# Attention over edges: destination masks as two tensor_scalar operations, and the first group's exponentials read from PSUM

## The chip, the cores and the metric

The kernel runs on one core of a Trainium2 chip. The time is the device time of one execution in microseconds (us), taken as the median of several runs. The engines are named as in the profile: PE (TensorE, matrix products; PEld is its loading of weights), DVE (VectorE), ACT (ScalarE), POOL (GpSimd), SP (SyncE, which only starts transfers here).

## The reference

The network has four blocks on 6250 nodes with 256 features, each added to its input: a graph sum over 200000 edges with two linear layers, a mixture of eight experts, a graph attention, and a second mixture. The change lies in the third, the attention:

```python
ft = jnp.einsum('nd,hdo->hno', features, W_fc)
a1 = jnp.einsum('hno,hoa->hna', ft, W_al)
a2 = jnp.einsum('hno,hoa->hna', ft, W_ar)
def head(ft_h, a1_h, a2_h, Wr_h):
    z = jax.nn.leaky_relu(a1_h[dst, 0] + a2_h[src, 0], NEG_SLOPE)
    e = _segment_softmax(z, dst, N)[:, None]
    accum = jax.ops.segment_sum(e * ft_h[src], dst, num_segments=N)
    return jax.nn.relu(accum + features @ Wr_h)
```

There are four heads of 64 features. The edges are sorted by destination, `dst`.

## The kernel before

The nodes are held in 49 blocks of 128. `attend` walks through the sorted edges in 832 steps; a step takes up to 256 edges that end in one block, as two groups of 128 edges (`G = 2`). Each partition holds one edge of each group. The steps run in 52 rounds of 16 (`ASLOTS`), and a table tells each step its first edge and its block.

In a step, in the order of the data:

- SP loads the step's pairs of source and destination into `cols`, one edge to a partition, and the destinations once more into `rows`, spread over all partitions.
- POOL starts two indirect transfers (line 2014, one for each group), here called gathers. Each fetches 128 source rows into `gathered`: 256 features and 8 score terms. POOL waits for `cols` and for the sum of the step 16 before.
- DVE makes two masks (`make_masks`). `to_edge` (line 2038) has a one where the edge of a column ends in the node of a partition; it is one tensor_scalar that compares 256 destinations with one node number for each partition. `is_dst` (line 2042) is the same the other way round: DVE first takes the block's first node from the two destinations of each partition (`dst_in`, line 2033, a tensor_scalar on 128x2), and then compares the 128 lane numbers, read twice, with `dst_in` by one tensor_tensor of 128x256. All of these operands lie in SBUF.
- PE brings the destination's score terms to the edges with `to_edge` (`expand`, line 2112, into `node_ps` in PSUM).
- DVE adds them to the gathered terms (`make_terms`, line 2051) and takes the leaky ReLU (`make_scores`, line 2059).
- ACT takes the exponentials of both groups, 128x8, into columns 256 to 259 of `gathered` (line 2088), and multiplies the second group's features by them, one head at a time (line 2095).
- DVE multiplies the first group's 256 features by them (`weigh`, line 2066), a tensor_tensor with both inputs in `gathered`, that is, in SBUF.
- PE sums features and exponentials by destination with `is_dst` (`total`, line 2123, into `sums_ps`), and DVE adds the sums to the block's row of `acc` (`add`, line 2075; one input in PSUM, one in SBUF).

Every engine has its own queue of instructions. `pipeline` writes them out with a lag for each part: in DVE's queue, the masks of step u are followed by the terms of step u-2, the weighting of u-3, the scores of u-2 and the addition of u-5. ACT takes the exponentials of a step and then weighs the step before. Semaphores (`scores_ready`, `p_ready`, `lot0_ready`, `lot1_ready`, `masks_ready`, `summed`, `added`) tie the engines together. At the end of a round DVE and PE load the next 16 block numbers into registers (`Blocks.load`).

The destinations that `cols` holds are written to memory once, ahead of all this, by `load_and_sort` (lines 489 and 524), as integers.

## Time and profile before

| | us |
|---|---|
| median of 3 runs (5567.70 to 5573.14) | 5572.46 |
| profiled execution, its own time | 5564.5 |
| its span | 5562.6 |
| ahead of the first graph sum's stretch (0 to 550) | 550 |
| graph sum and first mixture (550 to 2948) | 2398 |
| attention, the edge steps (2948 to 5109) | 2161 |
| rest of the attention and second mixture (5109 to 5562) | 453 |

In the span POOL is busy for 61%, PE for 71%, DVE for 62% and ACT for 37%. These shares are means over stretches with different limits, so they say little of one stretch. In the timeline, each line has the start, the duration, the engine, the line of the kernel, the operation and its operands; in brackets stands the idle time of the engine ahead of it and what ended it. DVE starts an instruction before the one ahead has quite ended, so the pace is read from start to start.

### The profile page before, as it was taken

The page shows a single profiled execution, that of the slowest core. Times are in us where ns is not written, and L with a number is a line of the kernel's source. Part 1 is how long each engine was busy: PE and PEld are TensorE (multiplying, and loading weights), DVE is VectorE, ACT ScalarE, POOL GpSimd, SP SyncE. Part 2 cuts the span into 40 slices and gives each one's busy share as a digit, 9 for nine tenths or more (in the row PEclk, how much of TensorE's full clock was granted, in tenths as well). Part 3 has the DMA queues.
Part 4 walks back from the last instruction along what each step waited for, and adds up shares of the span by engine and source line. Part 5 has one row for each costly group of instructions (what it writes and reads, how often), then busy time and mean ns, then how long its engine had stood idle before and what let it go on. Part 6 is the DMA issues. An engine that isn't in the chain of part 4 may idle for free. (4 is left out here: it accounts for less than half of the span.)

```text
span 5562.6 us, 98941 instructions
## 1 busy us (share of the span) xinstructions
PE 3968.6 (71%) x20393; PEld 3225.5 (58%) x20394; DVE 3463.7 (62%) x10606; ACT 2066.5 (37%) x5999; POOL 3413.4 (61%) x3407
## 2 busy tenths in 40 slices
PE   0113666788888878789785777777777777775598
PEld 0112224666666766667674666666666666664498
DVE  8995334556655655557455666666666666666576
ACT  2210002333243433334353444444444444443454
POOL 0213776777777777777206777777777777777200
PEclk9555558999899998989897777777777777776799
DMA  2102555666666666667415766766666666665100
GB/s 77 40 30 74 157 156 161 183 179 195 187 184 191 188 188 176 196 174 208 86 49 153 181 162 157 157 155 157 155 156 156 156 158 156 156 157 130 39 20 27
DMA packets 550122, 788.18 MB, mean 142 GB/s; under 512 B 198948, under 2 KB 415371, under 8 KB 549703
## 3 DMA queue, kind: packets, MB, share of 16 engines
q0 software_dynamic: 186624, 552.67, 36.8%
q1 hardware_dynamic: 363204, 232.08, 17.2%
q8 instruction: 124, 2.03, 0.2%
q14 instruction: 170, 1.39, 0.1%
HBM read 739.22 MB, written 38.76 MB: 140 GB/s over the span
## 5 line engine op out<-in xcount | busy, mean ns | idle before, releaser
L1018 POOL DMA_INDIRECT near_rows<-xn_dram,first_nodes x1660 | 1631.8, 983 | 552.5 <-issue 375.3
L2014 POOL DMA_INDIRECT att_gathered<-rows_dram,att_cols x1664 | 1646.1, 989 | 523.7 <-issue 415.8
L2123 PE MATMUL att_sums_ps<-att_gathered,att_is_dst 128*128 128x260 f32 x3328 | 1290.3, 526 | 332.8 <-ACT att_gathered L2095 313.4
L2123 PEld LDWEIGHTS att_sums_ps<-att_gathered,att_is_dst 128*128 128x128 f32 x3328 | 770.3, 256 | 465.5 <-DVE att_is_dst L2042 329.5
L2095 ACT ACTIVATE att_gathered<-att_gathered 128x64 f32<-128x64 f32 x3328 | 872.1, 332 | 0.0
L2112 PEld LDWEIGHTS att_node_ps<-keep_node,att_to_edge 128*128 128x128 f32 x3328 | 659.2, 248 | 324.5 <-issue 236.8
L1034 PE MATMUL mix_near_ps<-near_rows,near_is_src 128*128 128x256 bf16 x4230 | 655.2, 284 | 230.9 <-DMA near_rows<-xn_dram,first_nodes 163.2
L2112 PE MATMUL att_node_ps<-keep_node,att_to_edge 128*128 x3328 | 544.5, 273 | 207.2 <-DVE att_to_edge L2038 207.2
L1079 DVE TENSOR_TENSOR first_acc<-mix_near_ps,first_acc 128x256 f32 x705 | 297.5, 422 | 528.9 <-PE mix_near_ps L1034 454.5
L1034 PEld LDWEIGHTS mix_near_ps<-near_rows,near_is_src 128*128 128x128 bf16 x4230 | 361.5, 101 | 454.2 <-issue 258.0
L1583 ACT ACTIVATE mix_hidden<-mix_wide,w_bn 128x448 f32<-128x448 f32 x448 | 324.1, 723 | 808.3 <-PE mix_wide L1428 804.4
L2088 ACT ACTIVATE att_gathered<-att_scores 128x8 f32<-128x8 f32 x832 | 173.6, 209 | 1194.0 <-DVE att_scores L2059 1185.4
L2075 DVE TENSOR_TENSOR keep_acc<-att_sums_ps,keep_acc 128x260 f32 x832 | 351.0, 422 | 140.8 <-PE att_sums_ps L2123 140.6
L1711 DVE TENSOR_TENSOR mix_h_low<-mix_hidden,mix_h_high 128x448 fp32r<-128x448 f32 x448 | 278.8, 622 | 145.1 <-ACT mix_h_high L1588 131.9
L2033 DVE TENSOR_SCALAR att_dst_in<-att_cols,keep_block_base 128x2 f32<-128x2 int32 x832 | 190.0, 228 | 281.9 <-issue 281.9
L1051 DVE TENSOR_TENSOR near_is_src<-keep_lane,first_local 128x256 bf16<-128x256 bf16 x830 | 347.6, 419 | 6.2 <-PEq L134 3.3
L2051 DVE TENSOR_TENSOR att_terms<-att_node_ps,att_gathered 128x16 f32<-128x16 f32 x832 | 140.7, 169 | 336.4 <-DMA att_gathered<-rows_dram,att_cols 320.8
L2042 DVE TENSOR_TENSOR att_is_dst<-keep_lane,att_dst_in 128x256 f32<-128x256 f32 x832 | 345.2, 415 | 0.0
L2066 DVE TENSOR_TENSOR att_gathered<-att_gathered 128x256 f32<-128x256 f32 x832 | 344.9, 415 | 0.2 <-issue 0.2
L2038 DVE TENSOR_SCALAR att_to_edge<-att_rows,keep_node_id 128x256 f32<-128x256 int32 x832 | 315.6, 379 | 4.1
L428 PE MATMUL prep_turn_ps<-keep_ident,prep_keys 128*128 128x128 f32 x286 | 65.1, 415 | 343.4 <-DVE prep_keys L586 324.7
L1034 PE MATMUL near_sums_ps<-near_rows,near_is_src 128*128 128x256 bf16 x750 | 189.2, 392 | 121.1 <-DMA near_rows<-xn_dram,first_nodes 75.5
(325 smaller groups left out, 6869.4 us busy)
## 6 DMA issues: line engine op xcount, KB each, us to landing
att_rows<-dst_list SPq DMA_DIRECT2D x832, 128.0 KB
mix_weights<-in_L_ffn_W SPq DMA_DIRECT2D x112, 256.0 KB
att_gathered<-rows_dram,att_cols POOLq DMA_INDIRECT x1664, 2.8
near_rows<-xn_dram,first_nodes POOLq DMA_INDIRECT x1660
mix_weights<-in_L_ffn_Wo SPq DMA_DIRECT2D x56, 256.0 KB
att_cols<-pair_list SPq DMA_DIRECT2D x832, 2.0 KB
xn_dram<-prep_parts SPq DMA_DIRECT2D x7, 1344.0 KB
rows_dram<-mix_rows SPq DMA_DIRECT2D x49, 132.0 KB
```

Of the source, the lines that this page charges most:

```text
L1018: pool.indirect_dma_start(out=near.rows[:, t % RING, :], out_offset=None, in_=keep.xn_dram[:, :], in_offset=bass.IndirectOffsetOnAxis(ap=k ...
L1034: last = pe.matmul(sums_ps[at // 2 % 2][:, 0:D], near.is_src[:, at % NEAR_MASKS, :], near.rows[:, at % RING, n * D:(n + 1) * D], start=(d ...
L1051: dve.tensor_tensor(near.is_src[:, slot:slot + 2, :], spread(keep.lane16[:, :].rearrange("p (d c) -> p d c", d=1), every), spread(keep.loc ...
L1583: act.activation(hidden[:, m, here], wide[t % 2][:, 0:HALF], ACT.Relu, bias=keep.bn[:, 2 * n + 1, cols + m:cols + m + 1], scale=keep.bn[:, ...
L2014: pool.indirect_dma_start(out=gathered[:, u, g, :], out_offset=None, in_=keep.rows_dram[:, :], in_offset=bass.IndirectOffsetOnAxis(ap=cols ...
L2038: dve.tensor_scalar(to_edge[:, m, :, :], rows[:, m, :].rearrange("p (q g) -> p g q", g=G), keep.node_id[:, blocks[u]], None, ALU.is_equal) ...
L2042: dve.tensor_tensor(is_dst[:, m, :, :], spread(keep.lane[:, :].rearrange("p (g n) -> p g n", g=1), every), spread(dst_in[:, u, :].rearrang ...
L2066: dve.tensor_tensor(row, row, spread(gathered[:, at, 0, D:ROW].rearrange("p (h o) -> p h o", o=1), [P, HEADS, DO]), ALU.mult).then_inc(lot ...
L2075: dve.tensor_tensor(here, sums_ps[u % TILES][:, 0:ROW].rearrange("p (b d) -> p b d", b=1), here, ALU.add).then_inc(added, 1)
L2095: last = act.activation(row, row, ACT.Copy, scale=gathered[:, at, 1, D + h:D + h + 1])
L2112: last = pe.matmul(node_ps[u % TILES][:, g * 2 * HEADS:(g + 1) * 2 * HEADS], to_edge[:, u % MASKS, g, :], keep.node[:, blocks[u], :].rearr ...
L2123: last = pe.matmul(sums_ps[u % TILES][:, 0:ROW], is_dst[:, u % MASKS, g, :], gathered[:, u % ASLOTS, g, 0:ROW], start=(g == 0), stop=(g == ...
```

## The change

`is_dst` is no longer made from `dst_in`. Instead, two tensor_scalar operations (new line 2039), one for each group, add the block's first node to the lane numbers and compare the result with the destination itself; both per-partition operands (the block's first node and the destination) are read from SBUF as floats. For this, the destinations in the list of pairs are written as floats (lines 489 and 524). `dst_in` and its semaphore are gone.

ACT takes the exponentials of the first group a second time, 128x4, into free columns of `node_ps` in PSUM (new line 2086), ahead of those of both groups (new line 2087). The weighting (new line 2063) takes its factors from there and so has one input in SBUF and one in PSUM. It waits for the new semaphore `p0_ready`; ACT's new instruction waits for the weighting of four steps before.

```diff
--- before.py
+++ after.py
@@ -486,7 +486,7 @@
                 dve.memset(x[:, NB - 1, :], 0.0).then_inc(x_pad, 1)
                 seq.done(dve.memset(eps[:, :], 1e-5))
                 dve.memset(padding[:, 0, :], NOWHERE).then_inc(pads_ready, 1)
-                dve.memset(padding[:, 1:3, :].rearrange("p a (b t) -> p (a b) t", t=2)[:, :, 1], NOWHERE).then_inc(pads_ready, 1)
+                dve.memset(padding[:, 1:3, :].rearrange("p a (b t) -> p (a b) t", t=2)[:, :, 1].bitcast(F32), float(NOWHERE)).then_inc(pads_ready, 1)
 
                 dve.wait_ge(made, 2)
                 then(dve.tensor_scalar(odd[:, :], odd[:, :], 1, None, ALU.bitwise_and))
@@ -521,7 +521,7 @@
                     then(dve.tensor_scalar(row_of[:, :], row_ps[0:NB + 1, 0:1], float(ER - 1), None, ALU.min))
                     dve.tensor_copy(row_index[:, :], row_of[:, :]).then_inc(row_ready, 1)
                     dve.tensor_copy(pairs[:, :, 0], edges[:, 0, :]).then_inc(pairs_ready, 1)
-                    dve.tensor_copy(pairs[:, :, 1], edges[:, 1, :]).then_inc(pairs_ready, 1)
+                    dve.tensor_copy(pairs[:, :, 1].bitcast(F32), edges[:, 1, :]).then_inc(pairs_ready, 1)
 
                 def norm_scales():
 
@@ -1911,7 +1911,6 @@
         s = Scope(nc, ctx, "att")
         cols = s.sb("cols", [P, ASLOTS, G, 2], I32)
         rows = s.sb("rows", [P, MASKS, STEP], I32)
-        dst_in = s.sb("dst_in", [P, ASLOTS, G])
         is_dst = s.sb("is_dst", [P, MASKS, G, P])
         to_edge = s.sb("to_edge", [P, MASKS, G, P])
         gathered = s.sb("gathered", [P, ASLOTS, G, GROW])
@@ -1923,6 +1922,7 @@
         node_ps = [s.ps(f"node_ps{u}", [P, 512]) for u in range(TILES)]
         sums_ps = [s.ps(f"sums_ps{u}", [P, 512]) for u in range(TILES)]
         acc = keep.xn
+        p_ps = [node_ps[u][:, P:P + HEADS] for u in range(TILES)]
 
         tables_in = s.sem("tables_in")
         x_in = s.sem("x_in")
@@ -1934,12 +1934,12 @@
         terms_ready = s.sem("terms_ready")
         scores_ready = s.sem("scores_ready")
         p_ready = s.sem("p_ready")
+        p0_ready = s.sem("p0_ready")
         lot0_ready = s.sem("lot0_ready")
         lot1_ready = s.sem("lot1_ready")
         summed = s.sem("summed")
         added = s.sem("added")
         zeroed = s.sem("zeroed")
-        order = s.sem("order")
         turn = s.sem("turn")
 
         def upto(i, u):
@@ -2019,29 +2019,26 @@
 
             @block.vector
             def _(dve):
-                every = [P, G, P]
                 dve.wait_ge(tables_in, 32)
                 dve.sem_inc(added, TILES)
+                dve.sem_inc(lot0_ready, TILES)
                 dve.memset(acc[:, :, :], 0.0).then_inc(zeroed, 1)
                 dve.wait_ge(zeroed, 1)
                 blocks = Blocks(dve, "att_dve", 5)
 
                 def make_masks(i, u):
                     m = u % MASKS
-
-                    dve.wait_ge(cols_in[u], slot_use(i, u) * 16)
-                    dve.tensor_scalar(dst_in[:, u, :], cols[:, u, :, 1], keep.block_base[:, blocks[u]],
-                                      None, ALU.subtract).then_inc(order, 1)
 
                     dve.wait_ge(rows_in[m], slot_use(i, u, MASKS) * 16)
                     dve.wait_ge(summed, upto(i, u + ASLOTS - MASKS))
                     dve.tensor_scalar(to_edge[:, m, :, :], rows[:, m, :].rearrange("p (q g) -> p g q", g=G),
                                       keep.node_id[:, blocks[u]], None, ALU.is_equal).then_inc(masks_ready, 1)
 
-                    dve.wait_ge(order, upto(i, u))
-                    dve.tensor_tensor(is_dst[:, m, :, :], spread(keep.lane[:, :].rearrange("p (g n) -> p g n", g=1), every),
-                                      spread(dst_in[:, u, :].rearrange("p (g n) -> p g n", n=1), every),
-                                      ALU.is_equal).then_inc(masks_ready, 1)
+                    dve.wait_ge(cols_in[u], slot_use(i, u) * 16)
+                    for g in range(G):
+                        last = dve.tensor_scalar(is_dst[:, m, g, :], keep.lane[:, :], keep.block_base[:, blocks[u]],
+                                                 cols[:, u, g, 1:2].bitcast(F32), ALU.add, ALU.is_equal)
+                    last.then_inc(masks_ready, 1)
 
                 def make_terms(i, u):
 
@@ -2061,9 +2058,9 @@
 
                 def weigh(i, u):
                     at = u % ASLOTS
-                    dve.wait_ge(p_ready, upto(i, u))
+                    dve.wait_ge(p0_ready, upto(i, u))
                     row = gathered[:, at, 0, 0:D].rearrange("p (h o) -> p h o", h=HEADS)
-                    dve.tensor_tensor(row, row, spread(gathered[:, at, 0, D:ROW].rearrange("p (h o) -> p h o", o=1), [P, HEADS, DO]),
+                    dve.tensor_tensor(row, row, spread(p_ps[u % TILES].rearrange("p (h o) -> p h o", o=1), [P, HEADS, DO]),
                                       ALU.mult).then_inc(lot0_ready, 1)
 
                 def add(i, u):
@@ -2085,6 +2082,8 @@
                 def exponentials(i, u):
                     at = u % ASLOTS
                     act.wait_ge(scores_ready, upto(i, u))
+                    act.wait_ge(lot0_ready, upto(i, u))
+                    act.activation(p_ps[u % TILES], scores[:, at, 0, :], ACT.Exp).then_inc(p0_ready, 1)
                     act.activation(gathered[:, at, :, D:ROW], scores[:, at, :, :], ACT.Exp).then_inc(p_ready, 1)
 
                 def weigh(i, u):
@@ -2115,7 +2114,7 @@
 
                 def total(i, u):
                     pe.wait_ge(masks_ready, 2 * upto(i, u))
-                    pe.wait_ge(lot0_ready, upto(i, u))
+                    pe.wait_ge(lot0_ready, upto(i, u) + TILES)
                     pe.wait_ge(lot1_ready, upto(i, u))
 
                     pe.wait_ge(added, upto(i, u))
```

DVE's queue around the masks, in the steady rounds. Before, from the scores of one step to the weighting in the next (`att_sums_ps` is what `total` has summed, `keep_acc` is `acc`):

```order
L2059 SCALAR_TENSOR_TENSOR att_scores<-att_terms 128x8
L2075 ISA
L2075 TENSOR_TENSOR keep_acc<-att_sums_ps,keep_acc 128x260
L2033 ISA
L2033 TENSOR_SCALAR att_dst_in<-att_cols,keep_block_base 128x2
L2038 REGISTER_ALU
L2038 TENSOR_SCALAR att_to_edge<-att_rows,keep_node_id 128x256
L2041 REGISTER_ALU
L2042 TENSOR_TENSOR att_is_dst<-keep_lane,att_dst_in 128x256
L2051 TENSOR_TENSOR att_terms<-att_node_ps,att_gathered 128x16
L2066 TENSOR_TENSOR att_gathered<-att_gathered 128x256
```

The same place now:

```order
L2056 SCALAR_TENSOR_TENSOR att_scores<-att_terms 128x8
L2072 ISA
L2072 TENSOR_TENSOR keep_acc<-att_sums_ps,keep_acc 128x260
L2034 ISA
L2034 TENSOR_SCALAR att_to_edge<-att_rows,keep_node_id 128x256
L2039 REGISTER_ALU
L2039 TENSOR_SCALAR att_is_dst<-keep_lane,keep_block_base,att_cols 128x128 x2
L2046 REGISTER_ALU
L2048 TENSOR_TENSOR att_terms<-att_node_ps,att_gathered 128x16
L2063 TENSOR_TENSOR att_gathered<-att_gathered,att_node_ps 128x256
```

A small tensor_scalar ahead of `to_edge` is gone, one tensor_tensor has become two tensor_scalar behind it, and the weighting reads a second tensor, in PSUM; nothing else has changed its place.

In ACT's queue the new instruction stands ahead of the exponentials that all the rest of ACT's step reads. The queues of POOL, PE and SP have the same instructions in the same order.

## Rows read from the trace of the kernel before

**Rows 1.** table by stretches: us, busy us (instructions), PEclk, DMA share, GB/s

```profile
2948.00:5109.00 2161.00, 1642.12 (x6656) 1392.10 (x6656) 1398.01 (x5824) 968.10 (x4160) 1646.13 (x1664) 0.73 0.68 158
```

**Rows 2.** tile view, the gathers: duration in ns, min/median/max

```profile
L2014 POOL DMA_INDIRECT att_gathered<-rows_dram,att_cols x1664: 942/946/1427, 2948.8 to 5100.6; - x185
```

**Rows 3.** groups by line, attention stretch: busy us, mean ns | idle before, releasers

```profile
L2014 POOL DMA_INDIRECT att_gathered<-rows_dram,att_cols x1664 | 1646.1, 989 | 523.7 <-issue 415.8 <-DMA att_cols<-pair_list 66.8 <-PE att_sums_ps L2123 40.8
L2042 DVE TENSOR_TENSOR att_is_dst<-keep_lane,att_dst_in 128x256 f32<-128x256 f32 x832 | 345.2, 415 | 0.0
L2066 DVE TENSOR_TENSOR att_gathered<-att_gathered 128x256 f32<-128x256 f32 x832 | 344.9, 415 | 0.2 <-issue 0.2
L2038 DVE TENSOR_SCALAR att_to_edge<-att_rows,keep_node_id 128x256 f32<-128x256 int32 x832 | 315.6, 379 | 4.1
L2088 ACT ACTIVATE att_gathered<-att_scores 128x8 f32<-128x8 f32 x832 | 173.6, 209 | 1194.0 <-DVE att_scores L2059 1185.4 <-issue 8.4
L2051 DVE TENSOR_TENSOR att_terms<-att_node_ps,att_gathered 128x16 f32<-128x16 f32 x832 | 140.7, 169 | 336.4 <-DMA att_gathered<-rows_dram,att_cols 320.8 <-PE att_node_ps L2112 14.0
```

**Rows 4.** waits in the attention stretch, POOL: us, times, longest us

```profile
POOL att_gathered L2014 <- issue: 415.8, 1365, 0.3
POOL att_gathered L2014 <- DMA att_cols<-pair_list: 66.8, 164, 17.1
POOL att_gathered L2014 <- PE att_sums_ps L2123: 40.8, 134, 0.3
```

**Rows 5.** timeline (start us, us): a weighting just ahead of a gather

```profile
3846.14 0.41 DVE L2066 TENSOR_TENSOR att_gathered<-att_gathered 128x256 f32<-128x256 f32 x1
3846.20 1.17 POOL L2014 DMA_INDIRECT att_gathered<-rows_dram,att_cols  x1 [0.30 <-issue]
```

**Rows 6.** timeline: an addition just ahead of a gather

```profile
3834.42 0.43 DVE L2075 TENSOR_TENSOR keep_acc<-att_sums_ps,keep_acc 128x260 f32 x1 [0.94 <-PE att_sums_ps L2123]
3834.53 0.95 POOL L2014 DMA_INDIRECT att_gathered<-rows_dram,att_cols  x1 [0.30 <-PE att_sums_ps L2123]
```

**Rows 7.** timeline: the masks of a step and a gather

```profile
3898.49 0.22 DVE L2033 TENSOR_SCALAR att_dst_in<-att_cols,keep_block_base 128x2 f32<-128x2 int32 x1
3898.61 0.35 DVE L2038 TENSOR_SCALAR att_to_edge<-att_rows,keep_node_id 128x256 f32<-128x256 int32 x1
3898.69 1.43 POOL L2014 DMA_INDIRECT att_gathered<-rows_dram,att_cols  x1 [0.30 <-issue]
3898.88 0.42 DVE L2042 TENSOR_TENSOR att_is_dst<-keep_lane,att_dst_in 128x256 f32<-128x256 f32 x1
```

**Rows 8.** timeline: first and last gather let in behind a to_edge

```profile
3039.47 0.35 DVE L2038 TENSOR_SCALAR att_to_edge<-att_rows,keep_node_id 128x256 f32<-128x256 int32 x1
3039.57 1.07 POOL L2014 DMA_INDIRECT att_gathered<-rows_dram,att_cols  x1 [0.30 <-issue]
...
5032.74 0.35 DVE L2038 TENSOR_SCALAR att_to_edge<-att_rows,keep_node_id 128x256 f32<-128x256 int32 x1
5032.87 1.03 POOL L2014 DMA_INDIRECT att_gathered<-rows_dram,att_cols  x1 [0.30 <-DMA att_cols<-pair_list]
```

**Rows 9.** timeline: a to_edge in mid-gather, and one in its later part

```profile
3825.66 0.95 POOL L2014 DMA_INDIRECT att_gathered<-rows_dram,att_cols  x1 [0.30 <-issue]
3825.97 0.35 DVE L2038 TENSOR_SCALAR att_to_edge<-att_rows,keep_node_id 128x256 f32<-128x256 int32 x1
...
3839.62 0.97 POOL L2014 DMA_INDIRECT att_gathered<-rows_dram,att_cols  x1 [0.30 <-issue]
3840.22 0.48 DVE L2038 TENSOR_SCALAR att_to_edge<-att_rows,keep_node_id 128x256 f32<-128x256 int32 x1
```

**Rows 10.** timeline, DVE: seven equal tensor_scalar, two per-partition operands each

```profile
2139.16 2.35 DVE L1706 TENSOR_SCALAR mix_rows<-mix_x_next,mix_aggr,mix_rstd 128x256 f32<-128x256 f32 x7
```

**Rows 11.** groups by line, whole run, DVE: copying the destinations

```profile
L524 DVE COPY prep_pairs<-prep_edges 125x1600 int32<-125x1600 int32 x1 | 1.0, 979 | 0.0
```

**Rows 12.** table by stretches of 8 us: PE at its lower clock

```profile
4016.00:4024.00 8.00, 8.00 (x26) 6.84 (x27) 4.95 (x22) 3.49 (x15) 6.17 (x7) 0.50 0.67 156
```

## The prediction

> **What bounds the kernel now.** I read the table by stretches first, since the change touches the attention's edge steps alone: 2161 us, in which PE is busy for 1642, DVE for 1398, ACT for 968 and POOL for 1646 [rows 1]. That names no limit yet, for no engine is full. The tile view of the gathers does: 1664 of them run from 2948.8 to 5100.6, that is, from end to end of the stretch [rows 2], two to a step, at 2151.8 / 831.5 = 2.59 us a step. The groups by line give POOL 1646.1 us of gathers and 523.7 of idle time ahead of them, together 2170, which is the whole stretch [rows 3]. The waits say what that idle time is: 1365 times 0.3 us put down to POOL's own issuing, and 0.3 us at the longest behind PE [rows 4]; only the 17.1 us behind the first load are a real wait. So POOL never waits for anybody in the steady state. It takes a gather, pauses 0.305 us (415.8 / 1365), takes the next. It bounds the stretch, and DVE waits for it: 320.8 us ahead of the terms are spent on gathers that haven't landed [rows 3].
>
> What can shorten the stretch is then only the length of a gather. The median is 946 ns, the shortest 942, the longest 1427 [rows 2], and the mean 989 [rows 3]. The excess over the median, 1664 x 0.043 = **72 us**, is the most that any edit on DVE or ACT can give back.
>
> **Where the excess comes from.** Here the timeline has to be read, DVE beside POOL. A weighting starts at 3846.14, a gather at 3846.20; the gather takes 1.17, 0.22 too much, so it was kept out until 0.28 behind the weighting's start [rows 5]. An addition of the same size starts 0.11 ahead of a gather, and the gather takes its 0.95 [rows 6]. The one has both inputs in SBUF, the other one in PSUM. The masks do the same as the weighting: with `to_edge` at 3898.61 and `is_dst` at 3898.88, a gather from 3898.69 takes 1.43, which is `is_dst`'s start plus 0.29 [rows 7]. Behind a `to_edge` alone, the release comes 0.21 to 0.22 after its start [rows 8]. Of the 33 gathers in the stretch that start 0.10 to 0.17 us behind a `to_edge`, 27 were let in between the two masks (the first and the last of the 33 are shown [rows 8]), and 6 had to wait for `is_dst` too; a share of 0.18.
>
> So three instructions of a step can keep a gather out, for L = 0.29 (weighting), 0.29 (`is_dst`) and 0.22 us (`to_edge`). If gathers come at any time of the step alike, each costs L squared / 2 x 1664 / 2.59, that is 642 x L squared / 2: 27.0, 27.0 and 15.5 us. The gathers that miss the gap behind `to_edge` (0.22 x 642 = 141, of which 0.18) wait 0.29 more: 7.4. Sum 77, against 72 measured. I scale by 0.93.
>
> **The change, part by part.** *The weighting* reads its factors from PSUM and becomes an instruction of the addition's kind, which kept nothing out [rows 6]: minus 27.0. Its length stays about that of the addition, 0.43 [rows 6] against a mean of 415 ns [rows 3].
>
> *`is_dst`* turns from one tensor_tensor into two tensor_scalar of 128 elements: minus 27.0, plus twice the hold of such an operation, which the trace does not have. `to_edge` is its nearest relative, a tensor_scalar of 256 elements that holds for 0.22. From `dst_in` to `to_edge` it is 0.12 from start to start, from there to `is_dst` 0.27 [rows 7], so 128 elements fewer take some 0.07 off: 0.15 if the second per-partition operand adds nothing. With two such operands, seven operations take 2.35 us [rows 10]; less the last one's 0.41 that is 0.32 apart, 0.05 more than `to_edge`. So at most some 0.21. I take 0.18, the middle: 10.4 us each.
>
> *The chain* is now `to_edge`, first half, second half, each about 0.26 behind the last (0.32 less 0.07). Of 141 gathers that meet `to_edge` and 0.18 x 642 = 116 that meet the first half, the share of 0.18 misses the gap and waits 0.26 more: 6.6 and 5.4.
>
> Sum after: 15.5 + 10.4 + 10.4 + 6.6 + 5.4 = 48.3, times 0.93 = 45 us, against 72. The gain is **27 us**; with holds of 0.15 and no gap missed it is 44, with 0.21 it is 19. If neither mask nor weighting held anything, it would be 72.
>
> *DVE's own time* grows: `dst_in` and `is_dst` took 0.12 and about 0.33 from start to start, the halves take 0.26 each, 0.07 more a step. That is hidden by the wait for gathers (320.8 / 832 = 0.39 a step) [rows 3]; uncovered it would cost 832 x 0.07 = 58 us. *ACT* gets one more small instruction, at 209 ns like the exponentials [rows 3] 174 us in all, beside 1194 us of idle time ahead of those. The exponentials and four weighings stand behind it in ACT's queue, and PE's sum waits for these, up to 0.2 us later; DVE adds that sum only two steps on, and POOL needs it 16 steps on. Uncovered it is 174 us. Its wait for the weighting four steps back is long over. The writing of the destinations as floats changes an instruction that runs once, of 0.98 us [rows 11]; I count nothing, a microsecond at most either way. No transfer moves.
>
> The profiled execution's own time is 5564.5, so it would come to 5537.5. It lies 8.0 under the median of the runs; taken off the median, the forecast is 5572.46 - 27 = **5545**.
>
> **A rule against the change.** A `to_edge` that starts 0.31 us into a gather leaves both at their length (0.35 and 0.95); another, 0.60 in, takes 0.48 [rows 9]. So the later part of a gather makes a tensor_scalar wait, but a tensor_scalar does not visibly make that part wait. The Trainium skill, page "SBUF — State Buffer", section "Who interferes with whom", says otherwise: there, a tensor_scalar that reads one tensor through two ports takes the read and the write port that VectorE shares with GpSimd for its whole length, while a tensor_tensor with two SBUF inputs only stands in the way of GpSimd's reads. By it the change swaps the milder obstacle for the harder one, and GpSimd's descriptors would be kept from being written as well. By the rule, the sum would be that of the fourth rival below; by the rows, the 27 us stand.
>
> **The rivals.**
> - *The three masks close up* (slower). If gathers never get in between, each that meets the chain waits for its end: 36.3 + 141 x 0.52 + 116 x 0.26 = 140, times 0.93 = 130 us against 72, so 58 more: 5630. For it: the one long delay [rows 7]. Against it: 27 of 33 [rows 8]. It decides from a share of missed gaps of about a half, where the excess reaches 72. Chance 0.09.
> - *Another engine takes over* (no change). At PE's lower clock (a granted 0.50, 1.2 GHz) PE fills 8 us with 26 products [rows 12], at 8 to a step 3.25 steps, 2.46 us a step. The new pace of POOL is (2152 - 27) / 832 = 2.55. That is near, and ACT's later sums push the same way. Against it, the mean clock is 0.73 and PE has 24% of the stretch idle [rows 1]. The time stays at 5572. Chance 0.19.
> - *The halves hold nothing*, because with two per-partition operands they take one element at a time through one input. Then only `to_edge` is left, 15.5 x 0.93 = 14, and the gain is 57: 5515. Against it: the pace of 0.32 [rows 10] is too fast for 256 elements at `is_dst`'s rate and a fixed part as long as `dst_in`'s. Chance 0.13.
> - *Each gather can be stopped at a second point*, its later part, by the three tensor_scalar. That adds their 45 us once more: 90 against 72, 18 slower: 5590. Against it: the `to_edge` in mid-gather [rows 9], and the 72 us that are explained without it. Chance 0.07.
>
> **How the numbers follow.** The forecast, some 19 to 44 us faster, has 0.52. A measurement of this kernel tells a change from none at about 0.2%, 11 us. Faster by more: 0.52 + 0.13 = 0.65. Within: 0.19. Slower: 0.09 + 0.07 = 0.16. The range goes from 5506, beyond the third rival, to 5588, beyond no change and short of the two slower cases, which with the far end of the gains are the 2 in 10 left out.
>
> **What would show it.** The mean gather should fall from 989 to about 973 ns (946 + 45 us / 1664), the pauses between gathers stay at 0.30, the weighting no longer stand beside a long gather, and long gathers be found at the masks alone. A step's pace should be 2.55. A mean gather above 989 would show the first or the fourth rival, the length of the single delay telling which; POOL waiting for PE or for `cols` by more than 0.3 would show the second. The prediction is wrong if the excess stays although the weighting is out of it, or if POOL no longer bounds the stretch.

## The result and the profile after

The changed kernel takes 5510.98 us (median of 4 runs, 5498.25 to 5513.70), the kernel before 5572.8 beside it (5567.70 to 5575.10): a ratio of 0.9884 [0.9872, 0.9896], 62 us or 1.2% faster. The forecast was 5545. The direction held, the gain is more than twice the forecast 27 us, and the time lies inside the range.

The page of the changed kernel gives the span, and for each engine its busy us, share and instructions:

```profile
span 5496.5 us, 100606 instructions
PE 3948.2 (72%) x20393; PEld 3212.0 (58%) x20394; DVE 3490.1 (63%) x10606; ACT 2144.3 (39%) x6831; POOL 3349.9 (61%) x3407
```

The attention stretch in the table by stretches (us; busy us and instructions of PE, PEld, DVE, ACT, POOL; PEclk, DMA share, GB/s) answers to [rows 1]:

```profile
2948.00:5045.00 2097.00, 1624.67 (x6656) 1380.64 (x6656) 1423.55 (x5825) 1047.10 (x4992) 1583.29 (x1664) 0.74 0.72 163
```

It is 64 us shorter (2161 to 2097), and POOL's busy time in it fell by 63 (1646 to 1583). DVE is busy for 26 us more and ACT for 79 more, in less time. So the whole gain lies in the gathers. Their tile view (ns, shortest/median/longest) answers to [rows 2]:

```profile
L2014 POOL DMA_INDIRECT att_gathered<-rows_dram,att_cols x1664: 942/946/1190, 2947.7 to 5037.0; - x185
```

Shortest and median are the same to the nanosecond, and only the long end has gone, from 1427 to 1190. A step takes (5037.0 - 2947.7) / 831.5 = 2.51 us, where it took 2.59 and 2.55 was forecast. The groups by line of the stretch (busy us, mean ns | idle before, releasers) answer to [rows 3]:

```profile
L2014 POOL DMA_INDIRECT att_gathered<-rows_dram,att_cols x1664 | 1583.6, 952 | 524.0 <-issue 410.4 <-DMA att_cols<-pair_list 79.1 <-PE att_sums_ps L2122 34.5
...
L2039 DVE TENSOR_SCALAR att_is_dst<-keep_lane,keep_block_base,att_cols 128x128 f32<-128x128 f32 x1664 | 503.4, 352 | 0.0
L2063 DVE TENSOR_TENSOR att_gathered<-att_gathered,att_node_ps 128x256 f32<-128x256 f32 x832 | 339.1, 408 | 0.0
L2034 DVE TENSOR_SCALAR att_to_edge<-att_rows,keep_node_id 128x256 f32<-128x256 int32 x832 | 310.9, 374 | 287.3 <-issue 287.1
...
L2048 DVE TENSOR_TENSOR att_terms<-att_node_ps,att_gathered 128x16 f32<-128x16 f32 x832 | 140.2, 169 | 256.0 <-DMA att_gathered<-rows_dram,att_cols 244.8 <-PE att_node_ps L2111 9.9
```

The mean gather fell from 989 to 952 ns, so the excess over the median, 1646.1 - 1664 x 0.946 = 72 us before, is now 1583.6 - 1574.1 = 9.5. The idle time ahead of the gathers has not moved (523.7 and 524.0). The waits of POOL (us, times, longest us), to be set beside [rows 4]:

```profile
POOL att_gathered L2014 <- issue: 410.4, 1347, 0.3
...
POOL att_gathered L2014 <- DMA att_cols<-pair_list: 79.1, 204, 17.3
...
POOL att_gathered L2014 <- PE att_sums_ps L2122: 34.5, 113, 0.3
```

A pause is still 410.4 / 1347 = 0.305 us, and apart from the first load's 17.3 nothing longer stands there. POOL bounds the stretch as before. DVE still waits 244.8 us for gathers ahead of the terms.

Which instruction keeps a gather out, and for how long, is read from the timeline of the changed kernel (start us, us). The hold of an instruction is here the stretch of time behind its start in which a gather that starts has to wait; the gather is then longer by its wait.

```profile
3728.28 0.41 DVE L2063 TENSOR_TENSOR att_gathered<-att_gathered,att_node_ps 128x256 f32<-128x256 f32 x1
3728.47 0.95 POOL L2014 DMA_INDIRECT att_gathered<-rows_dram,att_cols  x1 [0.30 <-issue]
...
3738.39 0.34 DVE L2034 TENSOR_SCALAR att_to_edge<-att_rows,keep_node_id 128x256 f32<-128x256 int32 x1
3738.52 1.03 POOL L2014 DMA_INDIRECT att_gathered<-rows_dram,att_cols  x1 [0.30 <-issue]
...
3769.85 0.38 DVE L2039 TENSOR_SCALAR att_is_dst<-keep_lane,keep_block_base,att_cols 128x128 f32<-128x128 f32 x1
3769.97 0.95 POOL L2014 DMA_INDIRECT att_gathered<-rows_dram,att_cols  x1 [0.30 <-issue]
...
3783.70 0.36 DVE L2034 TENSOR_SCALAR att_to_edge<-att_rows,keep_node_id 128x256 f32<-128x256 int32 x1
3783.74 0.94 POOL L2014 DMA_INDIRECT att_gathered<-rows_dram,att_cols  x1 [0.30 <-issue]
...
3891.16 0.33 DVE L2039 TENSOR_SCALAR att_is_dst<-keep_lane,keep_block_base,att_cols 128x128 f32<-128x128 f32 x1
3891.34 0.98 POOL L2014 DMA_INDIRECT att_gathered<-rows_dram,att_cols  x1 [0.30 <-issue]
```

- The weighting, now with one input in PSUM, keeps nothing out: 135 gathers start 0.05 to 0.25 us behind one (the first at 2967.95, the last at 5021.99), and take 0.946 in the mean. Before, 186 did, with a mean of 1.066.
- A gather 0.13 behind a `to_edge` starts its work at about 3738.52 + 1.03 - 0.946, that is 0.21 to 0.22 behind the `to_edge`. But one that starts 0.04 behind it takes its 0.94. Fifteen gathers start 0.02 to 0.07 behind a `to_edge`, with a mean of 0.946 and none over 0.95. So the hold is not there from the instruction's start: it runs from about 0.08 to 0.22, **0.14 us long**.
- A half keeps nothing out for its first 0.12 us (24 gathers that start 0.04 to 0.12 behind it, mean 0.946); of the 48 that start 0.16 to 0.20 behind, the mean is 0.976 and the longest 1.00. The hold is from about 0.13 to 0.21, **0.08 us**.
- The gap behind `to_edge` is no longer missed: 69 gathers start 0.10 to 0.17 us behind one, and the longest takes 1.06, where 6 of 33 took over 1.3 before.

The kernel before shows the same beginning of the hold of `to_edge`, in a gather 0.04 behind one that takes its 0.95; 20 gathers start 0.02 to 0.06 behind a `to_edge` there, with a mean of 0.945:

```profile
3206.38 0.37 DVE L2038 TENSOR_SCALAR att_to_edge<-att_rows,keep_node_id 128x256 f32<-128x256 int32 x1
3206.42 0.95 POOL L2014 DMA_INDIRECT att_gathered<-rows_dram,att_cols  x1 [0.30 <-issue]
```

Every gather of a trace can also be put down to the instruction behind whose start it is let in. By this count the 72 us of before are 45 at `is_dst`, 23 at the weighting and 3 at `to_edge`; the 9.5 us now are 8 at `to_edge` and 2 at the halves.

Of the long gathers before, 91 take 1.23 to 1.26 us. Nearly all of them start 0.01 to 0.03 us ahead of an `is_dst`, which keeps them out all the same; of the 122 gathers that start there, 89 take over 1.2 us. And 40 of the 91 follow directly on another of them, as here:

```profile
3060.18 1.25 POOL L2014 DMA_INDIRECT att_gathered<-rows_dram,att_cols  x1 [0.30 <-issue]
3060.20 0.42 DVE L2042 TENSOR_TENSOR att_is_dst<-keep_lane,att_dst_in 128x256 f32<-128x256 f32 x1
...
3061.74 1.25 POOL L2014 DMA_INDIRECT att_gathered<-rows_dram,att_cols  x1 [0.31 <-issue]
3061.76 0.41 DVE L2042 TENSOR_TENSOR att_is_dst<-keep_lane,att_dst_in 128x256 f32<-128x256 f32 x1
```

A gather that was kept out and its pause take 1.25 + 0.305 us, and DVE's step takes 1.56 there, where it waits for nothing; so the next gather meets the next `is_dst` at the same place. This is a reading of the trace; no run tried it by itself.

### The profile page after: what moved, and what is told of

It is laid out like the page before. It is cut to its first block and busy times, and to the rows that moved or that the text cites. A ratio compares the mean times of both kernels' runs of the same rounds, so it can differ in the third digit from the quotient of the medians.

```text
span 5496.5 us, 100606 instructions
## 1 busy us (share of the span) xinstructions
PE 3948.2 (72%) x20393; PEld 3212.0 (58%) x20394; DVE 3490.1 (63%) x10606; ACT 2144.3 (39%) x6831; POOL 3349.9 (61%) x3407
## 5 line engine op out<-in xcount | busy, mean ns | idle before, releaser
L2014 POOL DMA_INDIRECT att_gathered<-rows_dram,att_cols x1664 | 1583.6, 952 | 524.0 <-issue 410.4
L2122 PE MATMUL att_sums_ps<-att_gathered,att_is_dst 128*128 128x260 f32 x3328 | 1273.5, 520 | 296.4 <-issue 158.1
L2086 ACT ACTIVATE att_node_ps<-att_scores 128x4 f32<-128x4 f32 x832 | 147.4, 177 | 1052.7 <-DVE att_scores L2056 1032.7
L2039 DVE TENSOR_SCALAR att_is_dst<-keep_lane,keep_block_base,att_cols 128x128 f32<-128x128 f32 x1664 | 503.4, 352 | 0.0
L2063 DVE TENSOR_TENSOR att_gathered<-att_gathered,att_node_ps 128x256 f32<-128x256 f32 x832 | 339.1, 408 | 0.0
L2048 DVE TENSOR_TENSOR att_terms<-att_node_ps,att_gathered 128x16 f32<-128x16 f32 x832 | 140.2, 169 | 256.0 <-DMA att_gathered<-rows_dram,att_cols 244.8
L1588 ACT CAST mix_h_high<-mix_hidden 128x448 fp32r<-128x448 f32 x448 | 253.7, 566 | 50.8
```

Source lines behind the costliest of these rows:

```text
L2014: pool.indirect_dma_start(out=gathered[:, u, g, :], out_offset=None, in_=keep.rows_dram[:, :], in_offset=bass.IndirectOffsetOnAxis(ap=cols ...
L2039: last = dve.tensor_scalar(is_dst[:, m, g, :], keep.lane[:, :], keep.block_base[:, blocks[u]], cols[:, u, g, 1:2].bitcast(F32), ALU.add, A ...
L2063: dve.tensor_tensor(row, row, spread(p_ps[u % TILES].rearrange("p (h o) -> p h o", o=1), [P, HEADS, DO]), ALU.mult).then_inc(lot0_ready, 1)
L2122: last = pe.matmul(sums_ps[u % TILES][:, 0:ROW], is_dst[:, u % MASKS, g, :], gathered[:, u % ASLOTS, g, 0:ROW], start=(g == 0), stop=(g == ...
```

## The experiments

Two theories stand against each other. **A**: long gathers come nearly all from the two tensor_tensor with both inputs in SBUF (`is_dst` and the weighting); a tensor_scalar holds only for the short times just read. **B**: the holds stand as the prediction has them (0.22 for `to_edge`, 0.18 for a half), and the larger gain came from elsewhere. A third, **C** in the texts below, is that something else in the change brings the gain, such as the dropped `dst_in` or ACT's new order. Each row below is that of the gathers from the groups by line of the attention stretch; "excess" is its busy time less 1574.1 us.

### Each half of the change alone

The weighting alone, on the kernel before (the buffers and the wait of PE's sum as in the change):

```diff
-                    dve.wait_ge(p_ready, upto(i, u))
+                    dve.wait_ge(p0_ready, upto(i, u))
...
-                    dve.tensor_tensor(row, row, spread(gathered[:, at, 0, D:ROW]...
+                    dve.tensor_tensor(row, row, spread(p_ps[u % TILES]...
...
+                    act.wait_ge(lot0_ready, upto(i, u))
+                    act.activation(p_ps[u % TILES], scores[:, at, 0, :], ACT.Exp).then_inc(p0_ready, 1)
```

> Only the weighting reads its factors from PSUM; the masks are those of before. Theory A (a tensor_scalar keeps a gather out only while it streams, some 0.14 us for to_edge and 0.08 for a half, and a gather that it has kept out is let in behind it; a tensor_tensor with two SBUF inputs keeps it out for 0.26 and also closes the gap behind to_edge): the mean gather falls from 989 to about 968 to 973 ns, the time by 27 to 35 us. Theory B (the sum on record): the weighting's 25 us go, 974 ns. Theory C (the gain comes from elsewhere, such as the dropped dst_in or ACT's new order): the mean gather stays at 989 and the time within 11 us.

Measured: 5527.20 us against 5553.89 of the kernel before on that chip, 0.9949 [0.9932, 0.9966]. The gathers, and from the timeline one just behind an `is_dst`:

```profile
L2016 POOL DMA_INDIRECT att_gathered<-rows_dram,att_cols x1664 | 1609.8, 967 | 524.1 <-issue 407.9 <-DMA att_cols<-pair_list 79.3 <-PE att_sums_ps L2128 36.9
```

```profile
3708.11 0.42 DVE L2045 TENSOR_TENSOR att_is_dst<-keep_lane,att_dst_in 128x256 f32<-128x256 f32 x1
3708.18 1.17 POOL L2016 DMA_INDIRECT att_gathered<-rows_dram,att_cols  x1 [0.30 <-issue]
```

The masks alone are the change without those lines:

```diff
-                    dve.tensor_tensor(row, row, spread(p_ps[u % TILES]...
+                    dve.tensor_tensor(row, row, spread(gathered[:, at, 0, D:ROW]...
...
-                    act.activation(p_ps[u % TILES], scores[:, at, 0, :], ACT.Exp).then_inc(p0_ready, 1)
```

> Only is_dst is made by two tensor_scalar; the weighting reads SBUF as before. Theory A: the weighting's 22 to 30 us of excess stay and the masks cost about 10, mean gather 965 to 970 ns, the time falls by 32 to 40 us. Theory B: weighting 25 and masks 45 us, 70 together, mean 988 ns, no change in time (within 5 us). Theory C: a gain like that of the whole change, 62 us, if the dropped dst_in is what counts.

Measured: 5534.85, 0.9965 [0.9952, 0.9977], 19 us faster; A gave 32 to 40 us and B no change. The gathers, and one just behind a weighting:

```profile
L2012 POOL DMA_INDIRECT att_gathered<-rows_dram,att_cols x1664 | 1614.1, 970 | 523.7 <-issue 414.3 <-DMA att_cols<-pair_list 72.9 <-PE att_sums_ps L2117 36.6
```

```profile
3703.48 0.41 DVE L2060 TENSOR_TENSOR att_gathered<-att_gathered 128x256 f32<-128x256 f32 x1
3703.57 1.14 POOL L2012 DMA_INDIRECT att_gathered<-rows_dram,att_cols  x1 [0.30 <-issue]
```

What follows: the weighting alone takes 36 us off the gathers (1646.1 to 1609.8), the masks alone 32 (to 1614.1), together 68, where the whole change takes 62.5. The two halves add up, nearly, in the gathers. In time they don't: 27 and 19 us are 46, where the whole change took 62 on its chip. The sums of gathers are set against a profile of another chip here (the kernel before was not profiled on this one), and a second profile of before, further down, has 6 us less; how much of the difference this explains is open. By the prediction the masks would have given 2 (27.0 + 15.5 + 7.4 against 48.3): this is where B falls. In each kernel the tensor_tensor that is left over still makes long gathers, 1.17 and 1.14 in the rows. Put down as above, the excess is 30 us at `is_dst` with the weighting changed (45 before), and 31 us at the weighting with the masks changed (23 before): what the one costs depends on the other.

### Is it the operation, or where its inputs lie?

`is_dst` stays one tensor_tensor, but its second input is written to PSUM; `to_edge` goes behind it, and PE's expansion waits for both masks. So the order of the two masks changes as well; what decides is the gathers that start just behind `is_dst`. Then the same with the change's weighting.

```diff
+        dst_ps = [node_ps[u][:, 2 * P:2 * P + G] for u in range(TILES)]
...
-                    dve.tensor_scalar(dst_in[:, u, :], cols[:, u, :, 1], ...
+                    dve.tensor_scalar(dst_ps[u % TILES], cols[:, u, :, 1], ...
...
-                                      spread(dst_in[:, u, :].rearrange("p (g n) -> p g n", n=1), every),
+                                      spread(dst_ps[u % TILES].rearrange("p (g n) -> p g n", n=1), every),
...
-                    pe.wait_ge(masks_ready, 2 * upto(i, u) - 1)
+                    pe.wait_ge(masks_ready, 2 * upto(i, u))
```

> Kernel before, but dst_in is written to PSUM, so that is_dst is still one tensor_tensor of the same length, with one SBUF input; is_dst now comes ahead of to_edge and PE waits for both. Theory A: no hold by is_dst and no closed gap, the weighting (22 to 30) and to_edge (6) remain, mean gather 963 to 968 ns, the time falls by 35 to 44 us. Theory B: (27 + 15.5) x 0.93 = 40 us remain, mean 970 ns, 32 us faster. If what counts is the length of is_dst and not where its inputs lie, nothing changes.

> The same with the weighting reading PSUM too: only to_edge can keep a gather out. Theory A: 6 to 8 us of excess, mean gather 950 ns, the time falls by about 64 to 66 us, as much as by the change or a little more. Theory B: 15.5 x 0.93 = 14 us, mean 954 ns, 57 us. Theory C: less than the change.

Measured: with `is_dst` alone 5531.17, 0.9958 [0.9942, 0.9975]; with both 5498.92, 0.9898 [0.9881, 0.9914]. The gathers of the first, one behind its `is_dst`, and the gathers of the second:

```profile
L2014 POOL DMA_INDIRECT att_gathered<-rows_dram,att_cols x1664 | 1615.3, 971 | 523.9 <-issue 407.3 <-DMA att_cols<-pair_list 82.5 <-PE att_sums_ps L2123 34.1
```

```profile
3740.70 0.42 DVE L2038 TENSOR_TENSOR att_is_dst<-keep_lane,att_node_ps 128x256 f32<-128x256 f32 x1
3740.82 0.94 POOL L2014 DMA_INDIRECT att_gathered<-rows_dram,att_cols  x1 [0.30 <-issue]
```

```profile
L2016 POOL DMA_INDIRECT att_gathered<-rows_dram,att_cols x1664 | 1587.7, 954 | 523.9 <-issue 413.5 <-DMA att_cols<-pair_list 73.5 <-PE att_sums_ps L2128 36.9
```

What follows: the same operation on the same shape, 0.42 us long, keeps nothing out as soon as one input lies in PSUM (181 gathers start 0.05 to 0.25 behind such an `is_dst`, mean 0.946). The excess is 41 us, as with the masks alone (40), and with both in PSUM 13.6, near the change's 9.5. So the gain doesn't need the tensor_scalar form, and it doesn't come from a dropped `dst_in`, which is still computed here (theory C); it comes from having no tensor_tensor with two SBUF inputs beside the gathers. The sizes of A were missed. The time fell by 23 us with `is_dst` alone, where A gave 35 to 44 and B 32, and by 55 with both, where A gave 64 to 66 and B 57; the mean gathers of 971 and 954 are nearer to B's 970 and 954 than to A's 963 to 968 and 950. Of the 41 us, 38 are let in behind the weighting, for which A gave 22 to 30, and 2 behind `to_edge`, where B has 14. The 13.6 are more than the 6 to 8 that A gave, since 109 gathers in this order start 0.11 to 0.13 us behind a `to_edge`, in its hold; that hold is no longer than before, for 27 gathers start 0.02 to 0.06 behind a `to_edge` and take 0.946 in the mean. So the agreement with B's 14 says nothing for a hold of 0.22.

### One more operation of each kind, in the changed kernel

An operation of 128x256 into a tile that nothing reads is put ahead of the weighting, on a chip on which the change itself ran as well. First that run:

> The changed kernel itself, beside which the next three are read, on their chip. All theories: 1.0 to 1.2% faster than before, mean gather about 952 ns.

Measured: 5503.10 against 5558.73, 0.9900 [0.9883, 0.9916]; the mean gather is 951. Now the additions:

```diff
+                    lanes = spread(keep.lane[:, :].rearrange("p (g n) -> p g n", g=1), [P, 2, P])
+                    dve.tensor_tensor(spare[:, :, :], lanes, lanes, ALU.is_equal)
```

> The changed kernel with one more tensor_tensor of 128x256 in every step, ahead of the weighting, both inputs in SBUF (the lane numbers twice), into a tile that nobody reads. Theory A: a hold of 0.26 us comes back, 22 to 30 us of excess, mean gather 965 to 970 ns, and the time rises by that and by what DVE's 0.33 us a step are more than its wait of 0.29: 22 to 60 us over after_again. Theory B: 0.29, 25 us, 967 ns. If sharing SBUF has nothing to do with it, the gathers stay at 952.

```diff
+                    dve.tensor_tensor(spare..., row, spread(p_ps[u % TILES]..., [P, HEADS, DO]), ALU.mult)
```

> The changed kernel with one more tensor_tensor of 128x256 at the same place, of the same length, but with one input in PSUM (the first group's features times their factors, into a tile that nobody reads). Theories A and B: no hold, mean gather 951 to 953 ns; the time rises by DVE's own part alone, 0 to 35 us over after_again, and in any case by less than in more_sbuf. If DVE's time is what counts, both rise alike.

```diff
+                    dve.tensor_scalar(spare[:, :, :], lanes, keep.node_id[:, 0:1], None, ALU.is_equal)
```

> The changed kernel with one more tensor_scalar of 128x256 at the same place (the lane numbers compared with one per-partition number, into a tile that nobody reads): the disputed hold by itself, beside other work. Theory A: it keeps a gather out for 0.14 us, 6 to 8 us of excess more, mean gather 955 to 957 ns. Theory B: for 0.22 us, 15 us and more, mean 961 to 966 ns, and more where it closes up with the masks. Time 5 to 25 us over after_again.

Measured: two SBUF inputs 5538.05, 0.9959 [0.9945, 0.9973]; one in PSUM 5508.82, 0.9913 [0.9896, 0.9929]; tensor_scalar 5505.40, 0.9903 [0.9887, 0.9920]. Groups by line and a place in the timeline, for two SBUF inputs:

```profile
L2015 POOL DMA_INDIRECT att_gathered<-rows_dram,att_cols x1664 | 1618.1, 972 | 524.1 <-issue 386.3 <-DMA att_cols<-pair_list 90.3 <-PE att_sums_ps L2125 47.6
...
L2065 DVE TENSOR_TENSOR att_spare<-keep_lane 128x256 f32<-128x256 f32 x832 | 342.8, 412 | 0.0
```

```profile
3724.83 0.41 DVE L2065 TENSOR_TENSOR att_spare<-keep_lane 128x256 f32<-128x256 f32 x1
3724.97 1.10 POOL L2015 DMA_INDIRECT att_gathered<-rows_dram,att_cols  x1 [0.30 <-DMA att_cols<-pair_list]
```

For one input in PSUM:

```profile
L2015 POOL DMA_INDIRECT att_gathered<-rows_dram,att_cols x1664 | 1591.8, 957 | 523.8 <-issue 407.9 <-DMA att_cols<-pair_list 80.2 <-PE att_sums_ps L2125 35.6
...
L2064 DVE TENSOR_TENSOR att_spare<-att_gathered,att_node_ps 128x256 f32<-128x256 f32 x832 | 338.2, 406 | 0.0
```

```profile
3726.62 0.41 DVE L2064 TENSOR_TENSOR att_spare<-att_gathered,att_node_ps 128x256 f32<-128x256 f32 x1
3726.81 0.95 POOL L2015 DMA_INDIRECT att_gathered<-rows_dram,att_cols  x1 [0.30 <-issue]
```

For the tensor_scalar:

```profile
L2015 POOL DMA_INDIRECT att_gathered<-rows_dram,att_cols x1664 | 1584.4, 952 | 524.1 <-issue 407.5 <-DMA att_cols<-pair_list 83.5 <-PE att_sums_ps L2125 33.0
...
L2065 DVE TENSOR_SCALAR att_spare<-keep_lane,keep_node_id 128x256 f32<-128x256 f32 x832 | 298.4, 359 | 0.0
```

What follows: the first two put the same work on DVE (342.8 and 338.2 us), yet one costs 35 us of time with 36 us of longer gathers (1618.1 - 1582.5 of the change's own run there; A gave 22 to 30 of excess), the other 6 us with 9 us of gathers. DVE's own 340 us are thus hidden nearly whole, and it is the second SBUF input that costs. The tensor_scalar costs 2 us; A, which gave 955 to 957 ns, was too high, B with 961 to 966 far too high. The 957 of the PSUM form is a small miss of A: the spare itself keeps none out (203 gathers start 0.05 to 0.25 behind it, mean 0.945). The longer ones stand at the halves, where the gathers now start at other times. This row pair of the same run (`x2` are both halves of a step) shows one:

```profile
3055.20 0.59 DVE L2040 TENSOR_SCALAR att_is_dst<-keep_lane,keep_block_base,att_cols 128x128 f32<-128x128 f32 x2
3055.30 1.06 POOL L2015 DMA_INDIRECT att_gathered<-rows_dram,att_cols  x1 [0.30 <-DMA att_cols<-pair_list]
```

Of 77 gathers that start 0.08 to 0.12 behind a first half, 50 take over 1.0 us here, and none of 13 does in the change. So the hold of a half can begin earlier than the 0.13 read there; why it does so here is not known.

### The kernel before once more, and the same cure in the stage before

A second profile of the kernel before, to see how much its gathers vary:

> The kernel before, profiled on the chip of these runs, whose runs of before lie some 15 us under those that the prediction was made against. Theory A: the first 2948 us are as they were, and the mean gather lies below 989 ns by those 15 us, at about 978 to 984, because the gathers meet the holds at other phases. If the chip is faster as a whole, the mean gather is 989 and the other stretches are shorter.

Measured, in one profiled run of 5567.48:

```profile
L2014 POOL DMA_INDIRECT att_gathered<-rows_dram,att_cols x1664 | 1640.1, 986 | 524.0 <-issue 409.2 <-DMA att_cols<-pair_list 78.0 <-PE att_sums_ps L2123 36.9
```

The excess is 66 us, 6 less than in the first profile; A had given a mean of 978 to 984, a little too low. Differences of some 6 us between two profiles are therefore not read as effects here, where nothing else bears them out. (Over the chips used, single runs of the kernel before go from 5544 to 5575; each ratio is against the runs on its own chip.)

The graph sums of the earlier stage make a mask by a tensor_tensor with two SBUF inputs beside gathers too. On the change, two tensor_scalar in its place:

```diff
-    dve.tensor_tensor(near.is_src[:, slot:slot + 2, :], spread(keep.lane16...), spread(keep.local[:, both]...), ALU.is_equal).then_inc(near.is_src_ready, 2)
+    for d in range(2):
+        one = ...
+        last = dve.tensor_scalar(near.is_src[:, slot + d, :], keep.lane16[:, :], keep.local[:, one], None, ALU.is_equal)
+    last.then_inc(near.is_src_ready, 2)
```

> The changed kernel, and the masks of the graph sum ahead of the attention made the same way: two tensor_scalar of 128 elements in place of one tensor_tensor of 128x256 with both inputs in SBUF (793 between 600 and 2700 us, where POOL takes 1591 gathers one behind the other, mean 984 ns). Theory A: the 0.26 us holds cost 793 x 0.26 squared / 2 x 0.758 gathers a us = 20 us there, which go; the mean gather of that stretch falls by about 12 ns and the time by 10 to 20 us against the changed kernel, to about 0.987 of before. If DVE, which gets 0.05 us more work a pair, decides there, the time stays or rises by up to 40 us. Theory B says the same of the gathers, with 25 us less what the two halves hold.

Measured: 5500.41, 0.9889 [0.9873, 0.9906]. A second run, beside the change on one chip:

> The changed kernel beside near_masks on one chip, both timed five rounds: 0.988 to 0.990 of before.

> near_masks again, beside the changed kernel. In its first profile POOL's last gather of the graph sum started 6 to 8 us earlier than in the changed kernel's two profiles and the attention's first 2 to 5 us earlier; if that is all, the time is 2 to 5 us lower and the two intervals overlap. Theory A's full 10 to 20 us would show as a ratio 0.002 to 0.004 lower.

Measured: the change 5499.57, 0.9890 [0.9874, 0.9907]; with the other masks 5499.53, 0.9893 [0.9877, 0.9910]. Groups by line from 600 to 2700 us, the gathers of that stage, first of the change, then with the other masks:

```profile
L1018 POOL DMA_INDIRECT near_rows<-xn_dram,first_nodes x1591 | 1565.3, 984 | 521.1 <-issue 356.8 <-PE mix_near_ps L1034 157.0 <-PE near_sums_ps L1034 7.3
```

```profile
L1018 POOL DMA_INDIRECT near_rows<-xn_dram,first_nodes x1591 | 1554.7, 977 | 526.0 <-issue 358.0 <-PE mix_near_ps L1034 163.7 <-PE near_sums_ps L1034 4.3
```

What follows: the gathers do get shorter, by 11 us between these two profiles, where A gave 20, but the idle time ahead of them grows by 5, most of it behind PE's products. Between the two profiles of the second pair, which ran on one chip, they get shorter by 19 us (1573.6 to 1554.2) and the idle time grows by 1; the change's own profiles differ by 8 us in this sum (1565.3 to 1573.6). The median time does not fall (by 0.04 us in that pair), so A's 10 to 20 us did not show. If something is left of them, it is under what these runs can tell apart. No version tried is clearly faster than the change.

## Why the prediction was right in direction and wrong in size

- **What bounds the kernel**: right. POOL's gathers fill the stretch before and after, the pause stays at 0.305 us, and the gain in the stretch (64 us) is that of the gathers (62.5).
- **Where the excess comes from**: half right. The tensor_tensor with two SBUF inputs holds as read, to 0.29 us after its start. The hold of `to_edge` was read wrongly: 0.22 is the time at which it lets a gather in, and was taken for the length of the hold. The gathers 0.04 behind a `to_edge` that are not kept out show that it begins only at about 0.08, and the trace of before had such gathers already (0.95 us for the one shown above).
- **The weighting, minus 27.0**: right in kind and near in size. By itself it gave 27 us of time and 36 of gathers, and 23 us of the excess of before are let in behind it.
- **`is_dst`, minus 27.0, against the halves, 10.4 each, and the missed gaps, 6.6 and 5.4**: wrong; this is the step that failed. The masks were to cost 49.9 us before and 48.3 after, so that their exchange would give back about 2 us; it gave 32 us of gathers by itself. The hold of the halves was taken from the 0.22 of `to_edge`, the end of a hold read as its length. With holds of 0.14 and 0.08, the sum of the same form is 642 x (0.14 x 0.14 + 2 x 0.08 x 0.08) / 2 = 10.4 us for all three masks, against 9.5 measured and 45 forecast. No gap is missed: what closed it before was the tensor_tensor behind `to_edge`, and behind a tensor_scalar the longest of 69 gathers takes 1.06. On the other side, `is_dst` had more to give than 27.0 and 7.4: 45 us of gathers were let in behind it.
- **The scale of 0.93**: the agreement of 77 with 72 was chance, since a `to_edge` taken too high (15.5 against 3) made up for an `is_dst` taken too low. With a hold from about 0.03 to 0.29, 0.26 us, for each tensor_tensor, the sum of before at even phases is 21.7 + 21.7 + 6.3 = 50, too little for the measured 72 and 66. The same shortfall shows where one such operation is added (21.7 by the sum, 36 measured). The gathers do not come at any time of the step alike, as the sum has it: in the series shown above, one after the other starts just ahead of an `is_dst`. How much of the shortfall this makes was not tried and stays open.
- **DVE and ACT**: right. Their added time is hidden: ACT's extra exponentials (832 at 177 ns) and DVE's halves left POOL's pauses as they were.
- **The rivals**: the masks did not close up, and PE did not take over. No gather is stopped at a second point by a tensor_scalar: the mean fell to 952 instead of rising. "The halves hold nothing" came nearest in size, 57 us against 62, though not for its reason: the halves follow each other in 0.26 us from start to start, as forecast, and they do hold, for 0.08 in the change.

## What to carry to other kernels

Where POOL issues indirect gathers one behind the other, read the spread of their lengths and not only the idle time: median against mean gave the 72 us that were to be had. A DVE tensor_tensor with both inputs in SBUF beside such gathers can cost more through them than through DVE; one input in PSUM does the same work without that, and a tensor_scalar nearly so. And a hold has two ends: look for the latest gather that is let out and for the earliest that is not kept out before its length goes into a sum.

## What the runs showed of the hardware

- A tensor_scalar keeps a gather out only in its middle (0.08 to 0.22 us behind its start for 256 elements; 0.13 to 0.21 for 128 with two per-partition operands in the change, from 0.09 on for most of them with the PSUM operation added). A gather that started 0.04 us behind it had passed already. The Trainium skill, page "SBUF — State Buffer", section "Who interferes with whom", has an operation in a mode that uses both ports, which a tensor_scalar can enter, hold the shared ports for the whole instruction. No run here shows in which mode these run; the rows show less than the whole length.
- A tensor_tensor of 128x256 with both inputs in SBUF keeps a gather out until 0.29 us behind its start (1.17 us for one that starts 0.06 behind a weighting [rows 5]), and one with one input in PSUM does not (1.17 and 0.94 us for a gather behind the two forms of `is_dst`). The same section of the Trainium skill says that a VectorE operation with two SBUF inputs stands in the way of GpSimd's reads, and that one with at most one input there, outside those modes, does not; there the runs agree.
- In the other direction, a `to_edge` that starts 0.60 us into a gather takes 0.48 us, and one at 0.31 its 0.35 [rows 9].
